# Near keys on 128 rows, an earlier last rescale, and FP4 rounding of the weights with a binade from ScalarE

## The diff under test

Three things are changed. The near products take all 128 rows of `near`, against a copy of the values (`vlow`) whose upper 64 rows are zero; that copy costs ScalarE one more pass over 64 rows per step, and the copy of the upper half of `near` into `far` moves ahead of the last levels. The last rescale of the queries (`last_queries`) comes ahead of the fourth feed-forward product. The weights are rounded as the inputs are: ScalarE takes the absolute value times 2^22 into bfloat16, and two VectorE passes round with it; before, VectorE masked the exponent itself, and GpSimd did a subtraction that falls away. The statistics and the norm of step 1 move from the first front into the levels of step 0.

```diff
-                        pe.matmul(to[0:HS, q * HS:(q + 1) * HS], near[0:HS, u, :], vv[0:HS, n, q], start=False, stop=(hb % 4 == 3 and q == 1))
+                        pe.matmul(to[0:HS, q * HS:(q + 1) * HS], near[:, u, :], vlow[:, n, q], start=False, stop=(hb % 4 == 3 and q == 1))
                         mm = pe.matmul(to[HS:L, q * HS:(q + 1) * HS], far[:, u, :], vv[:, n, q], start=False, stop=(hb % 4 == 3 and q == 1))
...
+            def keep_upper(step):
+
+                act.wait_ge(s_keep, before(step, KEPT) + 2)
+                if later(step):
+                    act.wait_ge(s_ymm, before(step))
+                act.copy(far[HS:P], near[HS:P]).then_inc(act_own, act_did.one())
+
             def keep_far(step):
 
-                act.wait_ge(s_keep, before(step, KEPT) + 2)
-                act.copy(far[HS:P], near[HS:P]).then_inc(act_own, act_did.one())
                 act.wait_ge(s_lev, through(step, 7))
...
+            def weight_abs(n):
+                act.wait_ge(s_wnorm, n + 1)
+                if n >= 2:
+                    act.wait_ge(s_wq, n - 1)
+                act.activation(blocked(wmg[:, n % 2]), weight_values(n), ACT.Abs, scale=HALF_STEP).then_inc(s_wabs, 1)
...
+                act.copy(vlow[0:HS], pair[0][0:HS].rearrange("p (n q j) -> p n q j", q=2, j=HS)).then_inc(act_own, act_did.one())
                 act.copy(vv[:], pair[0][:].rearrange("p (n q j) -> p n q j", q=2, j=HS)).then_inc(s_v, 1)
...
-                v.tensor_tensor(vbuf, blocks, bcast(sc[:, 1, :], BLOCK), ALU.mult).then_inc(dve_own, dve_did.one())
-                v.tensor_scalar(mbuf.bitcast(I32), vbuf.bitcast(I32), EXPONENT, None, ALU.bitwise_and).then_inc(dve_own, dve_did.one())
-                v.tensor_scalar(mbuf, mbuf, 1.0, MAGIC, ALU.max, ALU.mult).then_inc(dve_own, dve_did.one())
-                return v.scalar_tensor_tensor(vbuf, vbuf, BELOW, mbuf, ALU.mult, ALU.add)
...
+                normalise(weight_values(n), blocks, sc[:, 1, :], BELOW).then_inc(s_wnorm, 1)
+
+            def weight_round(n):
+                v.wait_ge(s_wabs, n + 1)
+                round_to_grid(weight_values(n), blocked(wmg[:, n % 2])).then_inc(s_wq, 1)
...
                 row_normalise(step, 0)
+                last_queries(step)
                 ffn_product(step, 3)
-                last_queries(step)
...
-                pool.tensor_tensor(blocked(piece), vbuf, mbuf, ALU.subtract).then_inc(pool_own, pool_did.one())
-                pool.wait_ge(pool_own, pool_did.total())
-                pool.tensor_tensor(blocks, blocks, bcast(wsc[:, n % 2, 0, :], BLOCK), ALU.mult).then_inc(s_wsc, 1)
+                pool.tensor_tensor(piece, weight_values(n), bcast(wsc[:, n % 2, 0, :], BLOCK), ALU.mult).then_inc(s_wsc, 1)
```

More of the change, by code:

```diff
@@ L57 @@
 GN_EPS = 1e-5 * H
-MAGIC = 1.5 * 2.0 ** 22
 BELOW = 1.0 - 2.0 ** -24
-EXPONENT = 0x7F800000
 HALF_STEP = 2.0 ** 22
@@ L167, in build @@
         far = sb("far", [P, UNITS, HS])
+        vlow = sb("vlow", [P, HBS, 2, HS])
         ktok = sb("ktok", [P, HALVES * B, P])
@@ L177, in build @@
         hmg = sb("hmg", [P, I], BF16)
+        wmg = sb("wmg", [P, 2, PIECE], BF16)
         hsc = sb("hsc", [P, 2, 2, 2 * NB])
@@ L216, in build @@
         s_z, s_xqn, s_att, s_hm, s_hqn, s_fo, s_wq = sem("s_z"), sem("s_xqn"), sem("s_att"), sem("s_hm"), sem("s_hqn"), sem("s_fo"), sem("s_wq")
-        s_wmix, s_wxx = sem("s_wmix"), sem("s_wxx")
+        s_wmix, s_wxx, s_wnorm, s_wabs = sem("s_wmix"), sem("s_wxx"), sem("s_wnorm"), sem("s_wabs")
         s_pinit, s_dx, s_xx, s_rk, s_vb = sem("s_pinit"), sem("s_dx"), sem("s_xx"), sem("s_rk"), sem("s_vb")
@@ L247, in row_blocks, with weight_values @@
             return row_padded(b)[:, :, 0:BLOCK]
-        def weight_buffers(n):
+        def weight_values(n):
             if n % 2:
-                return blocked(yy[:].rearrange("p b c -> p (b c)")[:, 0:PIECE]), blocked(sg[:].rearrange("p u c -> p (u c)"))
-            return hv[:, 0:2].rearrange("p u n k -> p (u n) k")[:, :, 0:BLOCK], blocked(ktok[:].rearrange("p n i -> p (n i)")[:, 0:PIECE])
+                return blocked(yy[:].rearrange("p b c -> p (b c)")[:, 0:PIECE])
+            return hv[:, 0:2].rearrange("p u n k -> p (u n) k")[:, :, 0:BLOCK]
         block = ctx.enter_context(nc.Block())
@@ L790, in front @@
                     hidden(prev, 1)
+                if not tail:
+                    weight_abs(0)
+                    weight_abs(1)
                 act.wait_ge(s_lora, through(step))
@@ L801, in front @@
                 act.activation(tdh[:], pair[0][:, 0:N // 2], ACT.Tanh).then_inc(s_tdh, 1)
+                if not tail:
+                    weight_abs(2)
                 if tail:
@@ L821, in front @@
                     head_abs(step)
+                    weight_abs(3)
                     weight_copy(0)
@@ L839, in front @@
                     silu(prev, 7)
-                else:
-                    head_xn(step + 1)
                 act.wait_ge(s_rmm, through(step))
@@ L845, in front @@
                 act.copy(rr[:], pair[1][:].rearrange("p (n t) -> p n t", t=L)).then_inc(s_r, 1)
+                if not tail:
+                    weight_abs(4)
                 if tail:
@@ L854, in front @@
                     hidden(prev, 3)
+                else:
+                    weight_abs(5)
             def finish(step):
@@ L873, in levels @@
                 silu(step, 2)
+                if not tail:
+                    head_xn(step + 1)
                 keep_block(step, 5)
+                keep_upper(step)
                 silu(step, 3)
@@ L924, in round_to_grid, with weight_norm @@
                 return v.scalar_tensor_tensor(blocks, binade, FLAT, blocks, ALU.max, ALU.subtract, reverse1=True)
-            def quantise_weights(blocks, vbuf, mbuf, sc):
-                block_scales(blocks, sc)
-                v.tensor_tensor(vbuf, blocks, bcast(sc[:, 1, :], BLOCK), ALU.mult).then_inc(dve_own, dve_did.one())
-                v.wait_ge(dve_own, dve_did.total())
-                v.tensor_scalar(mbuf.bitcast(I32), vbuf.bitcast(I32), EXPONENT, None, ALU.bitwise_and).then_inc(dve_own, dve_did.one())
-                v.wait_ge(dve_own, dve_did.total())
-                v.tensor_scalar(mbuf, mbuf, 1.0, MAGIC, ALU.max, ALU.mult).then_inc(dve_own, dve_did.one())
-                v.wait_ge(dve_own, dve_did.total())
-                return v.scalar_tensor_tensor(vbuf, vbuf, BELOW, mbuf, ALU.mult, ALU.add)
-            def weight_piece(n):
+            def weight_norm(n):
                 if n == 0:
@@ L943, in weight_piece @@
                     v.wait_ge(s_wsc, n - 1)
-                vbuf, mbuf = weight_buffers(n)
-                quantise_weights(blocked(raw[:, n * PIECE:(n + 1) * PIECE]), vbuf, mbuf, wsc[:, n % 2]).then_inc(s_wq, 1)
+                blocks, sc = blocked(raw[:, n * PIECE:(n + 1) * PIECE]), wsc[:, n % 2]
+                block_scales(blocks, sc)
+                normalise(weight_values(n), blocks, sc[:, 1, :], BELOW).then_inc(s_wnorm, 1)
+            def weight_round(n):
+                v.wait_ge(s_wabs, n + 1)
+                round_to_grid(weight_values(n), blocked(wmg[:, n % 2])).then_inc(s_wq, 1)
             def combine(st, o, count, eps, sign=1):
@@ L1169, in first_front @@
             def first_front(step):
+                weight_norm(0)
                 shift_mix(step)
-                weight_piece(0)
-                weight_piece(1)
+                weight_norm(1)
+                weight_round(0)
                 stream(step, W_MIX, 0, pair[0])
                 stream(step, K_MIX, 1, pair[1])
-                weight_piece(2)
+                weight_round(1)
+                weight_norm(2)
                 stream(step, V_MIX, 2, pair[1])
+                weight_round(2)
                 head_norm(step)
-                weight_piece(3)
+                weight_norm(3)
                 head_round(step)
+                weight_round(3)
                 stream(step, R_MIX, 3, pair[1])
@@ L1182, in first_front @@
                 weight_low(1)
-                head_stats(step + 1)
                 stream(step, G_MIX, 4, pair[0])
@@ L1186, in first_front @@
                 decay_tree(step)
-                weight_piece(4)
-                weight_piece(5)
+                weight_norm(4)
                 products(step)
+                weight_round(4)
+                weight_norm(5)
+                weight_round(5)
             def front(step):
@@ L1251, in levels @@
                 keep_level(step, 3)
+                if not tail:
+                    head_stats(step + 1)
                 ffn_product(step, 1)
@@ L1324, in scale_weights @@
                 pool.wait_ge(s_wq, n + 1)
-                piece = raw[:, n * PIECE:(n + 1) * PIECE]
-                vbuf, mbuf = weight_buffers(n)
-                pool.tensor_tensor(blocked(piece), vbuf, mbuf, ALU.subtract).then_inc(pool_own, pool_did.one())
-                pool.wait_ge(pool_own, pool_did.total())
```

(8 more changed lines are left out.)

## The program it belongs to

```python
xn = _layernorm(x)                       # x: (4, 1024, 256)
x = x + attention(xn, ...) + ffn(xn, ...)

# attention, one head, one position
kv = ki[:, None] * vi[None, :]
y = ri @ (S + uh[:, None] * kv)
S = di[:, None] * S + kv

# ffn: every input and every weight passes through
scale = max(max(abs(xb)) / 6, 1e-12)     # per block of 16
idx = searchsorted(_MID, abs(xb / scale))
q = _GRID[idx] * sign(xb) * scale        # grid 0, .5, 1, 1.5, 2, 3, 4, 6
ffn = linear(silu(linear(x, w_gate)) * linear(x, w_up), w_down)
```

## Where the time went without the edit

| | before |
|---|---|
| median of three runs | 798.94 us |
| the profiled execution, its own time | 799.46 us |
| its span | 797.7 us |
| TensorE busy | 708.9 us (89%) |
| VectorE busy | 567.6 us (71%) |
| ScalarE busy | 299.1 us (37%) |
| GpSimd busy | 274.0 us (34%) |
| mean granted TensorE clock, share of 2.4 GHz | 0.932 |
| the same from 126 to 130 us (near and far products) | 0.50 |
| from 60 to 80 us (first front): TensorE / VectorE busy | 11.45 / 19.35 us |

### Its profile

How to read it: one execution, slowest core, us unless ns; L and a number is a source line. 1 busy time by engine, 2 the same in 40 slices (tenths; PEclk the granted TensorE clock), 3 DMA queues, 4 the chain that set the end, 5 groups by cost and what they waited for, 6 DMA issues and landing times. The chain is left out here.

```text
span 797.7 us, 16469 instructions
## 1 busy us (share of the span) xinstructions
PE 708.9 (89%) x7002; PEld 521.7 (65%) x7002; DVE 567.6 (71%) x925; ACT 299.1 (37%) x540; POOL 274.0 (34%) x165
## 2 busy tenths in 40 slices
PE   0395679999999999999999999999999999999976
PEld 0142668578776677568766777568757777568755
DVE  1799755887679776887678775878678774877534
ACT  1133053343436252442436253543526253523211
POOL 1465203631254214531264224431263123440230
PEclk9987687999899998999899998999899998999789
DMA  6200000000000000000000100000000000000000
GB/s 204 94 0 1 2 2 1 1 27 29 2 0 1 28 29 1 1 27 30 2 0 1 29 29 1 1 27 29 2 0 1 2 29 1 1 1 29 1 1 26
DMA packets 14088, 13.80 MB, mean 17 GB/s; under 512 B 2048, under 2 KB 13760, under 8 KB 14016
## 3 DMA queue, kind: packets, MB, share of 16 engines
q1 hardware_dynamic: 14016, 12.76, 5.0%
HBM read 8.56 MB, written 4.19 MB: 16 GB/s over the span
## 5 line engine op out<-in xcount | busy, mean ns | idle before, releaser
L1315 POOL TENSOR_TENSOR xx<-xx,xnt 128x1024 f32<-128x1024 f32 x32 | 80.6, 2519 | 87.1 <-DVE xx L1008 87.1
L383 PE MATMUL ft<-wdn,raw 128*128 128x256 f32 (+1 forms) x384 | 99.2, 402 | 3.5 <-ACT raw L754 3.5
L1321 POOL TENSOR_TENSOR raw<-hv,hsc 128x704 f32<-128x704 f32 x32 | 44.3, 1385 | 159.1 <-DVE hv L924 159.1
L350 PE MATMUL gu<-wgu_hi,xqt_hi 128*128 128x352 f32 x256 | 94.3, 368 | 4.2 <-DVE hv L1023 4.2
L341 PE MATMUL pair<-xx,wproj 128*128 128x512 f32 x192 | 89.4, 616 | 3.5 <-POOL xx L1315 3.5
L383 PEld LDWEIGHTS ft<-wdn,raw 128*128 128x128 f32 (+1 forms) x384 | 70.7, 195 | 27.8 <-issue 16.0
L350 PE MATMUL gu<-wgu_lo,xqt_hi 128*128 128x352 f32 x256 | 84.2, 329 | 0.0
L350 PE MATMUL gu<-wgu_hi,xqt_lo 128*128 128x352 f32 x256 | 83.8, 327 | 0.0
L1080 DVE TENSOR_TENSOR rk_all<-rk_all,dt 128x1024 f32<-128x1024 f32 x48 | 58.9, 1226 | 25.3 <-PE pair L419 25.0
L753 ACT COPY raw<-ft 128x640 f32<-128x640 f32 x32 | 22.2, 692 | 139.9 <-PE ft L376 139.9
L733 ACT ACTIVATE sg<-gu 128x352 f32<-128x352 f32 x64 | 29.6, 463 | 113.6 <-PE gu L350 112.2
(11 more groups left out here) (146 smaller groups left out, 1347.6 us busy)
## 6 DMA issues: line engine op xcount, KB each, us to landing
xl<-in_x SPq DMA_DIRECT2D x8, 512.0 KB, 3.8
out<-raw SPq DMA_DIRECT2D x8, 512.0 KB, 2.8
raw<-in_w_gu SPq DMA_DIRECT2D x1, 1408.0 KB, 10.1
wproj<-in_w_proj SPq DMA_DIRECT2D x1, 1280.0 KB, 7.0
raw<-in_w_dn SPq DMA_DIRECT2D x1, 704.0 KB, 10.1
wblora<-in_b_lora SPq DMA_DIRECT2D x10, 32.0 KB, 1.9
walora<-in_w_lora SPq DMA_DIRECT2D x1, 160.0 KB, 3.1
wtdb<-in_td_b SPq DMA_DIRECT2D x2, 64.0 KB, 2.2
```

What stands on the lines that cost most here:

```text
L350: mm = pe.matmul(gu[:, part * 512:part * 512 + HI], xs[:, k, b * L:(b + 1) * L], ws[:, k, c0:c0 + HI], start=(n == 0), stop=(n == len(term ...
L383: mm = pe.matmul(dn, hxt[0:w, t, :], wdn[0:w, t, :], start=(t == 0), stop=(t == KT - 1))
L1315: pool.tensor_tensor(x3, x3, xnt0, ALU.add).then_inc(s_xx, 1)
L1321: pool.tensor_tensor(blocked(hx[:, b % 2, :]), row_blocks(b), bcast(hsc[:, b % 2, 0, :], BLOCK), ALU.mult).then_inc(s_hx, 1)
```

## On the chip

The edit saved 6.8% of the run time.

The changed kernel takes 743.31 us (median of four runs, 740.88 to 746.67) against 797.71 us of the kernel before in the same comparison: a ratio of 0.9322, 95% interval 0.9276 to 0.9367. That is 54 us less, where 64 were forecast.

The account below looks back on a forecast made before the run. The prediction took TensorE (89% busy) to bound the kernel, with VectorE binding in the first front. Its sum, 57 - 5 + 6 + 6 = 64 us, led from 799 to 735 us, 8 times in 10 between 716 and 756 us.

Parts of the forecast that it names:

- The change of row count as the price: In the 32 near and far products: changing row tiling at every product explains 290 ns each against 72 ns for key-value products.
- the shared PSUM bank: Rival for the block: products slow because near and far add into one PSUM bank; block stays 9.4 us; slower 0.02.
- The slower way: Block stays at 9.4 us and the extra values copy costs eight steps 1 us each: 807 us; chance of slower 0.02.
- 7.1 us less per step in the block: Near and far products on TensorE: 32 at 72 ns take 2.3 us instead of 9.4; 57 us over eight steps.
- Inputs ready early, 5 us off for new waits: Work behind the block has its inputs early, so nearly all the gain should arrive; 5 us taken off for new waits.
- 6 us for the last rescale of the queries: State products start at once with the rescale ahead of the product; TensorE waited 8.9 us in seven steps, 6 counted.
- 6 us for the first front: VectorE binds there; less work per weight piece and statistics moved out; 6 us counted of 9.2 us that TensorE waits.

## Afterwards

### Why the prediction was right, and where its sizes were off

**The main cause.** In the kernel before, 16 near products on 64 rows alternated with 16 far products on 128 rows, eight times over the sequence. A product then took 257 ns at the full granted clock (2.4 GHz) and 403 ns at half of it, and this block of 32 products 9.35 us. With the near products on 128 rows the block takes 1.95 us. The changed kernel with only that put back took 792.83 us against 743.31, and the kernel before with only that changed 746.71 against 798.30: it is 49 to 52 of the 54 us.

**The change of row count as the price, and not the shared PSUM bank: right.** The forecast took the price from a comparison with the neighbouring key-value products, 72 ns each at 128 rows by 64 columns. Grouping the 64-row products ahead of the 128-row ones, with the same additions into the same banks, brought them from 257 to 125 ns and the kernel to 732.43 us. The Trainium skill, TensorEngine Tiling (Array Packing), section Key Properties, says that "Changing tiling mode (not just tile) drains the TensorE"; these runs agree, with 257 ns at alternating row counts against 125 ns in groups. The slower way, with the block left at 9.4 us and 807 us in total, did not occur. Its 807 us also left out the 12 us that the forecast gave to the rescale and the first front, which do not depend on the block; with them it is 795 us.

**7.1 us less per step in the block: right in kind, 7.40 measured.** The forecast priced a product at 72 ns and it took 61. The 16 key-value products that gave 72 ns alternate their column halves, as near and far do. The 290 ns that the forecast read for a product before the change are a mean over both levels of the clock, 257 and 403 ns.

**Inputs ready early, 5 us off for new waits: this is the step that missed most.** VectorE idled 4.5 us at the end of the old block. I had not followed its work from there: the rounding of a hidden row, the output sum, the shift mix, the statistics, the product and the addition come one after another. With the block short, the second hidden transposes (TensorE's next work behind the key-value products) wait 2.35 us for the last of these, some 16 us in seven steps instead of 5. The transposes and the LoRA products behind the wait then run partly at the half clock, which costs another 1.4 us per step: the time from the key-value products to the LoRA products rose from 1.80 to 4.81 us, and that from there to the value projection by 0.73, 3.7 us in all. With 12 of the 16 statistics left out, 1.5 us of VectorE's time, each step became 2.9 us shorter and the kernel took 723.19 us, so VectorE's amount of work is what TensorE waits for. With the statistics only moved behind the addition the kernel took 740.56 us and TensorE waited elsewhere, so the order is not. With the near products grouped on 64 rows the block took 2 us more, the wait 2 us less, and the second hidden transposes came 14.8 us after the state products, as in the changed kernel.

**The clock, left out of the sum: it gave and took about the same.** The old block and the work behind it ran partly at a granted clock of 0.50. Now that work runs at 1.00, which is 1.66 us per step besides the block's own gain. Against it stands the new fall behind the wait for VectorE, with the hidden transposes at 1.51 us instead of 0.87 and the LoRA products at 4.34 instead of 3.60.

**6 us for the last rescale of the queries: 9 in its own place, nothing in the time.** TensorE's wait of 1.27 us per step did go, and the stretch that held it became 1.33 us shorter. But with the rescale put back behind the product the changed kernel took 744.03 us, the same. In the profiled execution of that run the wait for VectorE's addition was nearly as long (2.22 us per step instead of 2.35), but the clock stayed at 1.00 behind it, and the work there took 1.5 us less. So the lower clock, and not the wait for VectorE, took back what the early rescale gave. With the near products on 64 rows and the rescale early it was the clock as well: it fell 7.0 us after the state products began instead of about 9, and the step stayed at 88.6 us. What in the earlier rescale makes the clock fall sooner or more often stays open.

**6 us for the first front, the work ahead of the first step's levels: 3.0.** The first state products start at 110.66 us instead of 113.66. VectorE was relieved (43.80 to 38.99 us busy from 35 to 80 us), but the first weight piece now stands ahead of the shift mix, TensorE starts its products later, and VectorE idles 4.24 and 4.36 us for them. The kernel before with the near change alone reached its first state products 4.0 us later than the changed kernel, 114.62 against 110.66 us.

The sum was 64 us. Measured were 54.4 between the medians and 57.5 between the spans of the two profiled executions. Taken from one step of these traces and multiplied by its count, the terms are an estimate: 59 us for the block in eight steps (57 forecast), 12 for the full clock behind it in seven (not forecast), 16 off for the new wait and 10 off for the lower clock behind that (5 off forecast), 9 for the last rescale (6) and 3 for the first front (6). The total near the forecast is thus in part a balance of terms that were not in it.

### What to carry to other kernels

Look for neighbouring small matmuls whose row counts differ, and compare their start-to-start time with that of a run of one shape. Padding the smaller one with zero rows, or only grouping by shape, was worth 50 us or more here, where the two other parts of the change brought about 3. Before a shortened stretch is booked in full, follow each other engine's work from the last point where it idled to the next point where it is waited for; the gain ends where that chain is full. Then compare the granted clock of the same stretch in both traces: a wait that was really removed can come back as a lower clock. Here grouping on 64 rows (732.43 us) even beat padding to 128 rows (743.31 us), with a block twice as long.

### What the runs showed of the hardware

- The same 64-column product in float32 (two records in the trace) took 257 ns (403 at the half clock) when row counts of 64 and 128 alternate, 125 ns in groups of one shape and one column half, and 61 ns on 128 rows with alternating column halves. The last agrees with the Trainium skill, TensorEngine Tiling (Array Packing), section Key Properties, by which different tiles can load weights and multiply in parallel: 61 against 125 ns.
- The granted clock fell from 1.00 to 0.50 inside a stretch in which TensorE's busy time was full, 3.00 of 3 us (the alternating products). In the changed kernel it fell after TensorE had idled 2.35 us, with 0.65 us busy in 3. It did not do so each time: behind an idle time of 2.22 us, with 0.78 us busy in 3, it stayed at 1.00 in the profiled execution of the changed kernel with the last rescale put back. The step took 81.94 us there against 82.00, as the old wait for the rescale was back in it.
- A longer block with a steady clock made a shorter step: 4.02 us in the block and 80.63 us in the step with grouped products, against 1.95 and 82.00. The 2 us more in the block are 2 us less of waiting for VectorE (0.37 instead of 2.35). The 1.4 us are the clock: 0.67 less in the hidden transposes and 0.74 less in the LoRA products.
